# A conditioned, quantised feed-forward layer: z gets four buffers and is formed five tiles ahead

## The edit

z gets four buffers in place of two, GpSimd forms it for tile s+5 in step s, and before the loop it forms one tile more, tile 4, ahead of squaring the norm weights. GpSimd's product of a tile now waits for the conditioning of the tile four before it.

```diff
-SCALE_AHEAD = 4
+SCALE_AHEAD = 5
...
-        zT = sb("zT", [P, 2, KD, PER, N])
+        zT = sb("zT", [P, UNROLL, KD, PER, N])
...
                 x_loaded(pool, t)
-                done(pool, h_ready, t.ahead(-2))
-                pool.tensor_tensor(zT[:, t.j, :, :, :], xT[:, t.q, :, :, :], qemb_n[:, :, batches].unsqueeze(3).to_broadcast([P, KD, PER, N]),
+                done(pool, h_ready, t.ahead(-UNROLL))
+                pool.tensor_tensor(zT[:, t.q, :, :, :], xT[:, t.q, :, :, :], qemb_n[:, :, batches].unsqueeze(3).to_broadcast([P, KD, PER, N]),
                                    ALU.mult).then_inc(xq_ready, 1)
...
-                pool.tensor_tensor(zT[:, t.j, :, :, :], zT[:, t.j, :, :, :], total_q[:, t.j, :, :].unsqueeze(3).to_broadcast([P, KD, PER, N]),
+                pool.tensor_tensor(zT[:, t.q, :, :, :], zT[:, t.q, :, :, :], total_q[:, t.j, :, :].unsqueeze(3).to_broadcast([P, KD, PER, N]),
                                    ALU.add).then_inc(zT_ready, 1)
...
             scale_x(Tile(0, 2))
             scale_x(Tile(0, 3))
+            scale_x(Tile(0, 4))
             pool.wait_ge(normw_loaded, 16)
             pool.tensor_tensor(normw_squared[:], normw_rows[:], normw_rows[:], ALU.mult).then_inc(normw_squared_ready, 1)
...
-                    last = pe.matmul(ps_h[:, 0:D], zT[:, t.j, k, :, :].rearrange("p b n -> p (b n)"), w2c_sb[:, k, :],
+                    last = pe.matmul(ps_h[:, 0:D], zT[:, t.q, k, :, :].rearrange("p b n -> p (b n)"), w2c_sb[:, k, :],
```

## What the kernel has to compute

```python
# x (128, 32, 256), cond_1024 (128, 128); W3 (128, 256), W2 (256, 256), w13 (1408, 256), w2 (256, 704)
def _L0_cond_ref(v, q, W3, b3, W2, b2):
    q_emb = relu(q @ W3 + b3)
    n = v.shape[1]
    v_sum = sum(v, axis=1, keepdims=True)
    x = (n * v + v_sum) * q_emb[:, None, :]
    return relu(x @ W2 + b2)

def _quant_input(x):
    s = 127.0 / clip(max(abs(x), axis=-1, keepdims=True), 1e-05, None)
    return clip(round(x * s), -128.0, 127.0) / s

def _L0_ffn_ref(x, w13, w2, norm_w):
    xq = _quant_input(x)
    x1, x3 = split(einsum('bsd,fd->bsf', xq, w13), 2, axis=-1)
    gated = square(relu(x1)) * x3
    inner = gated * rsqrt(mean(gated * gated, axis=-1, keepdims=True) + 1e-05) * norm_w
    return einsum('bsh,dh->bsd', _quant_input(inner), w2)

out = x + _L0_ffn_ref(_L0_cond_ref(x, cond_1024, W3, b3, W2, b2), w13, w2, norm_w)
```

## Where the time went without the edit

| | before |
|---|---|
| median of 3 runs | 189.58 us (189.58 to 190.26) |
| the profiled execution, its own time | 189.33 us |
| its span in the profile | 187.3 us |
| granted TensorE clock, mean | 1.00 of full speed |
| TensorE matmul busy | 176.0 us (94%) |
| VectorE busy | 162.8 us (87%) |
| ScalarE busy | 131.4 us (70%) |
| GpSimd busy | 101.9 us (54%) |
| GpSimd, powers (L377) | 32 times, mean 720 ns |
| GpSimd, z, product (L344) | 31 times, mean 717 ns |
| GpSimd, z, addition (L352) | 31 times, mean 646 ns |
| chain that ended last, by engine | PE 78%, DVE 5%, ACT 5%, POOL 3% |

### Its profile

How to read it: one execution, slowest core, us unless ns; L and a number is a source line. 1 busy time by engine, 2 the same in 40 slices (tenths; PEclk the granted TensorE clock), 3 DMA queues, 4 the chain that set the end, 5 groups by cost and what they waited for, 6 DMA issues and landing times.

```text
span 187.3 us, 4207 instructions
## 1 busy us (share of the span) xinstructions
PE 176.0 (94%) x1136; PEld 158.1 (84%) x1136; DVE 162.8 (87%) x429; ACT 131.4 (70%) x233; POOL 101.9 (54%) x232
## 2 busy tenths in 40 slices
PE   5989996999999999999999999999999999999873
PEld 1558885999989988999989988999989999999762
DVE  1448899999999899999999899999999999998881
ACT  2256779677777688776777688776777778887930
POOL 1549956465555456665555456665555555644230
PEclk9999999999999999999999999999999999999999
DMA  6970220023222122323222122222222111114202
GB/s 181 380 259 28 84 58 28 5 86 88 84 84 71 43 71 67 84 84 84 84 84 68 46 70 67 84 84 84 84 84 82 59 47 40 56 63 121 75 28 88
DMA packets 14845, 15.77 MB, mean 84 GB/s; under 512 B 1649, under 2 KB 13810, under 8 KB 14834
## 3 DMA queue, kind: packets, MB, share of 16 engines
q1 hardware_dynamic: 14690, 15.38, 26.7%
q10 hardware_dynamic: 144, 0.26, 0.4%
HBM read 11.44 MB, written 4.19 MB: 83 GB/s over the span
## 4 chain that ended last, share of the span: by engine, by line
PE 78%; DVE 5%; ACT 5%; issue 5%; POOL 3%; DMA 2%; DVEq 0%; POOLq 0%; ACTq 0%
PE ps_x L433 36%; PE ps_out L460 20%; PE ps_h L415 17%; DVE g L577 3%; PE ps_turn_g L442 3%; DMA head_sb<-head 2%; ACT rr L538 2%; ACT r L535 2%; ACT iqT L526 1%; POOL powers L377 1%; POOL zT L352 1%; PE ps_turn_h L423 1%; DVE gq L626 1%; PE ps_out L399 1%; DVE hb L603 1%
## 5 line engine op out<-in xcount | busy, mean ns | idle before, releaser
L433 PE MATMUL ps_x<-w_hi,xqT 128*128 128x352 f32 x256 | 83.2, 327 | 0.3 <-ACT xqT L522 0.3
L433 PE MATMUL ps_x<-w_lo,xqT 128*128 128x352 f32 x256 | 82.2, 322 | 0.0
L377 POOL TENSOR_TENSOR powers<-squares,minus_half 128x2 f32<-128x2 f32 x32 | 23.0, 720 | 56.4 <-DVE squares L591 56.3
L433 PEld LDWEIGHTS ps_x<-w_hi,xqT 128*128 128x128 f32 x256 | 48.4, 189 | 1.1 <-ACT xqT L522 0.8
L460 PE MATMUL ps_out<-w_hi,iqT 128*128 128x256 f32 x180 | 46.6, 296 | 2.3 <-issue 1.4
L433 PEld LDWEIGHTS ps_x<-w_lo,xqT 128*128 128x128 f32 x256 | 48.3, 189 | 0.1
L554 ACT ACTIVATE gg<-g 128x704 f32<-128x704 f32 x32 | 25.4, 794 | 32.0 <-DVE g L577 32.0
L415 PE MATMUL ps_h<-w2c_sb,zT 128*128 128x256 f32 x128 | 37.0, 414 | 2.1 <-POOL zT L352 1.0
L460 PE MATMUL ps_out<-w_lo,iqT 128*128 128x256 f32 x150 | 37.0, 282 | 0.0
L460 PEld LDWEIGHTS ps_out<-w_hi,iqT 128*128 128x128 f32 x180 | 33.9, 189 | 2.8 <-issue 1.5
L626 DVE SCALAR_TENSOR_TENSOR gq<-g,powers,normw_rows 128x512 int8<-128x512 f32 x64 | 33.4, 561 | 0.9 <-POOL powers L377 0.5
(11 more groups left out here) (58 smaller groups left out, 182.5 us busy)
## 6 DMA issues: line engine op xcount, KB each, us to landing
x_res<-x SPq DMA_DIRECT2D x32, 128.0 KB, 2.1
out<-y SPq DMA_DIRECT2D x32, 128.0 KB, 1.7
xT<-x_turned SPq DMA_DIRECT2D x31, 128.0 KB, 2.1
w_raw<-w SPq DMA_DIRECT2D x4, 352.0 KB, 5.2
w_raw<-w SPq DMA_DIRECT2D x1, 768.0 KB, 4.2
normw_rows<-norm_w SPq DMA_DIRECT2D x1, 352.0 KB, 5.8
head_sb<-head SPq DMA_DIRECT2D x1, 321.0 KB, 3.8
w2c_sb<-w_cond ACTq DMA_DIRECT2D x1, 256.0 KB, 4.0
```

The costliest lines, as they stand in the source:

```text
L377: pool.tensor_tensor(powers[:, t.j, :], squares[:, t.j, :], minus_half[:], ALU.pow).then_inc(powers_ready, 1)
L433: last = pe.matmul(ps[:, bank, 0:HB], xqT[:, t.j, k, :], w[:, part, bank, k, :], start=(n == 0), stop=(n == len(parts) - 1))
```

## On the chip

The kernel now needs 1.9% more time.

| | before | after |
|---|---|---|
| median | 189.74 us | 193.14 us |
| ratio to before, 95% interval | | 1.0194 (1.0167 to 1.022) |
| profiled execution, its span | 187.3 us | 191.1 us |
| TensorE matmul busy | 176.0 us | 177.4 us |
| VectorE busy | 162.8 us | 162.7 us |

The change makes the kernel slower by 3.4 us. The engines do the same work; the span has grown.

What follows compares the result with a forecast made beforehand. The prediction took VectorE to set the pace, with no slack. It summed 189.58 us before, plus 3.3 for the late start, minus 0.3 for the loop, to near 192.6 us, range 189.6 to 194.2.

Steps and rivals of the forecast that it cites:

- the loop would keep its pace: Loop: TensorE's wait, 5.4 us together, passes from z to VectorE, which runs without slack; 0 to 0.5 us gained.
- the loop's gain: Loop: 0 to 0.5 us gained from forming z earlier; 0.3 us subtracted in the forecast time.
- The first delay: Start: norm weights squared behind tile 4's z, ending about 21.94 instead of 19.09; tile 0's floor and peak about 1.8 us later.
- The second delay: Start: tile 5's sum ends about 24.2, tile 0's powers near 26.5; VectorE's first rounding slips about 3.3 us in all.
- the way from the end of tile 5's sum to the end of the powers: Start, GpSimd: small product, addition, variance and power take about 2.2 us by their mean times.
- No slack to win it back: After the start: VectorE sets the pace and cannot recover the first rounding's slip of about 3.3 us.
- TensorE's clock: Rival stated with the experiments: TensorE's half clock from about 24 to 28 us costs the time; 193 us, no chance given.
- without a gap worth the name: Loop: VectorE runs practically without idle time, 5.37 us from one gate to the next, waiting for no matmul.

## Afterwards

### Why the time rose, and where the prediction was right or wrong

**The main cause.** The change moves work on GpSimd in the start of the kernel ahead of results that VectorE needs, and VectorE carries the delay to the end. With four buffers and z five tiles ahead in the loop, but the order of the start restored, the kernel took 190.18 us against 189.70 before and 193.14 with the change: 3.0 of the 3.4 us are gone. The two places add up: squaring the norm weights ahead of the z of tile 4 again gave 191.49 us (1.65 us back), taking the powers of tile 0 ahead of the z of tile 5 gave 191.85 us (1.3 us back), and both together 190.18 us.

**That the loop would keep its pace was right.** The prediction held that the 5.4 us for which TensorE's weight loads wait for z would pass into a wait for VectorE. Between the gates of tile 6 and tile 27 the kernel takes 109.66 us before and 109.66 after. Before, the conditioning's weight load waited for z, which ended at 89.06 us in one step, 0.17 behind VectorE's maximum of the tile before; after, the load starts 0.11 us behind that maximum. GpSimd now waits 22.9 us in all for VectorE's sums, and that costs the loop nothing. The 0.3 us that the sum had put down as the loop's gain were not there: the gain was 0.

**The first delay was right.** Tile 0's floor, the short VectorE operation ahead of its peak, was to come 1.8 us late because z of tile 4, and with it the squares of the norm weights, has to wait for a sum that VectorE makes behind its first gate. It came 1.70 us late in the trace, and the profile names the squares as what it waited 2.40 us for. In the old kernel with only this order changed, the loop and the buffers untouched, the time was 191.71 us.

**The second delay was right in kind and a little too large.** The powers of tile 0 were to wait for the z of tile 5 and for a sum that VectorE makes behind its peak, and the rounding of tile 0 was put 3.3 us late in all. It was 3.09. The term that was off is the way from the end of tile 5's sum to the end of the powers: put at 2.2 us by the mean durations, 26.72 - 24.73 = 1.99 in the trace. The means themselves (0.28, 0.65, 0.22 and 0.72 us) add up to 1.87, so the 2.2 held 0.3 us for gaps that the prediction did not name; in the trace the four took 1.72 us and the gaps 0.27.

**"No slack to win it back" held in the loop, but the delay did not stay fixed on the way there.** At tile 2 it was 3.51 us, as GpSimd's product now ran beside VectorE's small rounding (0.70 us in place of 0.35). By tile 6 it was 3.18, in the main because VectorE's large rounding behind the gate of tile 3, which had run beside GpSimd's addition before, now ran without it (1.01 us in place of 1.36). The prediction had neither, and that they nearly cancel is luck. From tile 6 to tile 27 the delay stayed at 3.18, and at the last gate it was 179.80 - 176.27 - 0.47 = 3.06. On top came what the prediction had not seen either: at the end GpSimd takes up the last powers 0.54 us behind the peak in place of 0.23. The same 0.3 us are in the kernel with the start restored (11.33 us from the last gate to the end, 11.03 before), and not in the old kernel with the squares formed late (189.4 - 178.41 = 10.99), so they go with z five ahead; what makes them was not found. The 3.06 and the 0.3 make up the 3.4 us that were measured. The forecast loss was 3.0: it lacked the 0.3 at the end, took off 0.3 for a gain that was not there, and had 0.2 too much in the second delay. The remaining 0.1 between the 192.6 us of the forecast and the measured 193.14 is in the time before, 189.58 us in the forecast and 189.74 beside the result.

**TensorE's clock was not the cause.** The profiled execution had a mean granted clock of 0.57 from 24 to 28 us, thus part of it at 1.2 GHz, after TensorE had stood idle for 1.95 us waiting for VectorE's late maximum. Another execution of the changed kernel with a mean granted clock of 1.00 took 193.11 us, the profiled one 193.13. VectorE had work of its own in that stretch, and the slow matmuls did not stop it.

**How the bound was read.** TensorE's matmuls are busy for 94% of the span and VectorE for 87%, and yet VectorE sets the pace. The page "Perfetto Trace Analysis" of the Trainium skill (section "Identifying the Most-Contended Engine") warns that matmul busy time says little about how near TensorE is to its limit; this trace agrees. What showed the bound was that VectorE's instructions stood nearly back to back, with no wait for a matmul in the loop, while the waits of TensorE's loads ended with VectorE's results. The prediction's "without a gap worth the name" was too strong: in three tiles of four VectorE stood idle for 0.2 to 0.4 us ahead of the residual addition of x, 3.6 us from 60 to 140 us before and 3.8 after. The profile names only VectorE's own floor for it. That VectorE sets the pace is thus read from the traces; no run made its step shorter to test it.

### What to carry to other kernels

A wait that is long in the list is worth what the next wait behind it leaves: here z came a whole step earlier, and the weight load began only 0.1 us sooner behind VectorE's maximum (0.11 us after it in place of 0.22), at an unchanged pace of VectorE. When a pipeline is made one tile deeper, read the start as its own stage: the extra tile ahead of the loop, and the first step, may want a result that is made only behind something they now block. Where an engine works in the order of its code, put what the pacing engine waits for ahead of what is formed for later.

### What the runs showed of the hardware

Two-input operations of VectorE and GpSimd disturbed each other here. With the order of the start restored, VectorE's split of 128x512 weights took 1.10 us beside GpSimd's addition and 0.69 in the kernel before, and the addition 1.22 us where its shortest is 0.61. The page "SBUF — State Buffer" of the Trainium skill (section "SBUF: two separate sides") says that a port pair is shared by the two, and that whichever starts first, a GpSimd operation that reads SBUF or a VectorE operation with two SBUF inputs, holds it for the whole instruction while the other blocks. The times fit that: the addition, issued at 26.00 during VectorE's peak, ended at 27.22, about half a microsecond after the peak did (26.75), and the split behind it at 27.77, 0.55 us after the addition.

A lower clock of TensorE went with a longer time in every kernel here: the ten executions with a mean granted clock of 0.986 or 0.987 took 0.6 to 1.7 us more than the median of the same kernel's other executions. One trace shows how. In the profiled execution of the kernel with only the squares of the norm weights put back ahead of the z of tile 4, this stretch (matmul, weight loads, VectorE, ScalarE, GpSimd busy in us, granted clock, DMA share, GB/s) has a clock of 0.71, after TensorE had stood idle for 1.48 us, and the gate behind it waited:

```profile
36.00:40.00 4.00, 4.00 (x23) 4.00 (x22) 3.54 (x12) 2.18 (x4) 1.18 (x4) 0.71 0.07 20
```

```profile
41.16 0.95 DVE L578 SCALAR_TENSOR_TENSOR g<-ps_x,inv,rr 128x704 f32<-128x704 f32 x1 [1.52 <-ACT rr L539]
```

ScalarE, which feeds that gate, had in turn waited 1.8 us for these matmuls. Of the eleven matmuls with w2 ahead of them, one began every 0.21 us. In the trace of the changed kernel TensorE had stood idle there as long (1.49 us), but the clock stayed at 1.00: the matmuls began every 0.12 us and the same gate did not wait. The execution at 0.71 took 192.21 us, the median of this kernel is 191.49. In the stretch from 24 to 28 us of the changed kernel, where VectorE had other work, a fallen clock held up no gate.
